# Linear attention and a routed expert layer on eight cores: a new order of projections, norms, q and k, and the last token's steps moved

### What is the reference?

```python
# x: (4, 4096, 1024); 16 heads, 16 features per head, 64 values per head
def attn(x):
    q, k, v = x @ Wq.T, x @ Wk.T, x @ Wv.T          # per head 16, 16, 64
    f = lambda a: outer(ln(a), ln(a)) / 4           # 16 -> 256 features; ln over the 16
    o = causal_linear_attention(f(q), f(k), v)      # chunks of 64, running state sum f(k) v
    z = sum(f(q) * cumsum(f(k)))
    return (o / (z + 1e-10)) @ Wo.T

def ffn(x):                                         # one expert per sequence
    last = x[:, -1, :]
    sel = argmax(softmax(gelu(last @ Wp1 + bp1) @ Wp2 + bp2))
    h = gelu(x @ W1[sel] + b1[sel])
    return x + 0.3 * ((h @ W2[sel] + b2[sel]) @ Wo + bo)

x = layernorm(x + attn(x))
x = layernorm(ffn(x))
```

### Which lines change?

In the first pass the projection of q and k of the next chunk is issued ahead of v of the present one, and the state is one chunk behind v. The 17 columns of the last token's features are turned at chunk 24 (`RT0`) and no longer after the pass. The last token's output leaves the output banks and goes through the transpose banks, in four parts, and is divided once, on one partition. Its router steps go from iterations 0 to 3 to iterations 1 to 5. In the iterations kq moves between the two halves of the output, the second qfT ahead of the second half of wo, and norm1 behind that qfT on ScalarE. The indices are read, and the weight gathers start, one iteration later; the first block of transposes is issued at row block 10 and not 8; GpSimd's additions of the bias wait for all norms and then come four at a time. Seven small constant loads become one, and the load of wk goes from four parts to two.

```diff
-T_ORDER = [("kq", 0), ("qfT", 0), ("qfT", 1), ("rt", 0)] ...
+T_ORDER = [("kq", 0), ("qfT", 0), ("qfT", 1), ("kq", 1)]
+RT_1 = {1: [("ro", 0), ("ro", 1)], 2: [("rt", 1)], 3: [("rt", 3)], 4: [("rt", 5)]}
+RT_2 = {1: [("ro", 2), ("ro", 3)], 2: [("rt", 2)], 3: [("rt", 4)], 4: [("rt", 6)]}
 # GpSimd
-                if i == 4:
+                if i == 5:
                     eng.wait_ge(s["idx"], 1)
...
+            eng.wait_ge(s["p_ps"], p_o(NO - 1, 1) + 1)
+            eng.wait_ge(s["x1"], NO)
             for i in range(NO):
-                eng.wait_ge(s["x1"], i + 1)
...
-                if i >= 4:
-                    eng.wait_ge(s["var2"], i - 3)
+                if i >= 4 and i % 4 == 0:
+                    eng.wait_ge(s["var2"], i)
                 eng.tensor_tensor(xb[i % 4], vx[i][:, 0:1024], BO, ALU.add).then_inc(s["xb"], 1)
 # SyncE
-            for off, nm, n in ((C_GB, "gamma", 16), (C_GB + 16, "beta", 16), (C_M, "cmask", 1), (C_BP2, "bp2", 8)):
-                eng.dma_start(CF[:, off:off + n], d[nm].broadcast_to([128, n])).then_inc(s["cst"], 16)
-            for off, nm, n in ((C_XL, "xl", 8), (C_WP2, "wp2", 8), (C_BP1, "bp1", 1)):
-                eng.dma_start(CF[:, off:off + n], d[nm]).then_inc(s["cst"], 16)
+            eng.dma_start(CF[:, C_GB:C_GB + 58], d["cst"]).then_inc(s["cst"], 16)
-                if i == 8:
+                if i == 10:
...
                     transposes(0)
 # TensorE, first pass
             begin()
+            qk(2)
+            state(0)
             for ci in range(2, 2 * NO):
-                project(ci)
+                if ci != LAST and ci + 1 < 2 * NO:
+                    qk(ci + 1)
...
+                if ci == RT0:
...
+                v_proj(ci)
+                if ci == LAST:
+                    qk(ci + 1)
+                if ci < 2 * NO - 1:
+                    state(ci - 1)
-                state(ci - 2)
 # TensorE, output iterations
                 output(i, 0)
+                if 0 < i < NO - 2:
+                    kq(i + 2)
                 output(i, 1)
-                if i == 0:
-                    kq(1)
-                elif i + 2 < NO:
-                    kq(i + 2)
                 if i + 1 < NO:
                     scores(i + 1, 0)
                     scores(i + 1, 1)
+                if i == 0:
+                    kq(2)
+                elif i == 1:
+                    router_out(0)
+                    router_out(1)
+                elif i in (2, 3, 4):
+                    router(2 * i - 3)
                 if i > 0:
                     wo(i - 1, 0)
                 oT(i)
                 if i + 1 < NO:
                     qfT(i + 1, 0)
                     scores(i + 1, 2)
                     scores(i + 1, 3)
+                    qfT(i + 1, 1)
-                if i in (1, 2, 3):
-                    router(2 * i)
+                if i == 1:
+                    router_out(2)
+                    router_out(3)
+                elif i in (2, 3, 4):
+                    router(2 * i - 2)
                 if i > 0:
                     wo(i - 1, 1)
-                else:
-                    router_out(0)
-                    router_out(1)
-                if i + 1 < NO:
-                    qfT(i + 1, 1)
-                if i == 0:
-                    kq(2)
-                if i in (0, 1, 2):
-                    router(2 * i + 1)
 # ScalarE, output iterations
-                if i >= 3:
-                    norm1(i - 3)
...
                     scores(i + 1, 2)
                     scores(i + 1, 3)
+                    qfT(i + 1, 1)
...
+                if i >= 3:
+                    norm1(i - 3)
                 if i >= 2:
                     std1(i - 2)
 # VectorE: the first half's bank is freed by itself, the last token divided once
-                                     p01[:].rearrange("p (a n) -> p a n", n=512)[:, :, 0:455], ALU.mult, ALU.add)
+                                     p01[:].rearrange("p (a n) -> p a n", n=512)[:, :, 0:455], ALU.mult,
+                                     ALU.add).then_inc(s["sfree"], 1)
...
-                    divide(pp[0], 1, olast[:, 0:512], 2)
-                    divide(pp[1], 1, olast[:, 512:1024], 3)
+                    if half == 0 and i == 2:
+                        last_outputs()
+                    if half == 0 and i in (3, 4):
+                        router(2 * i - 4)
```

More of the change, by code:

```diff
@@ L29 @@
 HEAD = [POS.index(p) for p in range(H)]
[L32 to L39, removed]
+C_SC, C_ME, C_MO, C_OMM, C_EPS, C_EPS4 = 0, 1, 2, 4, 5, 6
+C_M8, C_GB, C_XL, C_WP2, C_BP1, C_BP2, C_M, C_B1, C_B2 = 8, 268, 300, 308, 316, 317, 325, 326, 342
+C_E8, C_ONE, C_N = 350, 358, 486
+T_ORDER = [("kq", 0), ("qfT", 0), ("qfT", 1), ("kq", 1)]
+RT_1 = {1: [("ro", 0), ("ro", 1)], 2: [("rt", 1)], 3: [("rt", 3)], 4: [("rt", 5)]}
+RT_2 = {1: [("ro", 2), ("ro", 3)], 2: [("rt", 2)], 3: [("rt", 4)], 4: [("rt", 6)]}
+for _i in range(NO):
     T_ORDER += [("kq", _i + 2)] if _i + 2 < NO else []
+    T_ORDER += RT_1.get(_i, [])
     T_ORDER += [("oT", _i)]
[L42 to L45, removed]
+    T_ORDER += [("qfT", 2 * _i + 2), ("qfT", 2 * _i + 3)] if _i + 1 < NO else []
+    T_ORDER += RT_2.get(_i, [])
 T_AT = {u: n for n, u in enumerate(T_ORDER)}
@@ L57, in q_n, with v_n @@
     return ci if ci <= LAST else ci + 1
+RT0 = 24
+def v_n(ci, w):
+    return 2 * ci + w + (1 if ci >= RT0 else 0)
 def p_o(i, half):
-    return half if i == 0 else 3 * i + 1 + half
+    return half if i == 0 else 3 * i - 1 + half
 def p_wo(i):
-    return 3 * i + 6 if i < NO - 1 else 49
+    return 3 * i + 4 if i < NO - 1 else 47
 def p_out(i):
-    return 50 + i
+    return 48 + i
 def g_h(st, ft):
@@ L90, in build_nc @@
     for name, shape in [
[L91 to L94, removed]
+        ("xo", [NO, 128, 1024]), ("xw", [NO, 128, 1024]), ("xres", [T // 2, D]), ("cst", [128, 58]),
+        ("wq", [128, 2048]), ("wk", [128, 2048]), ("wv", [128, 8192]), ("wo", [128, 8192]),
+        ("wp1", [128, 1024]),
         ("W1", [E * 1024, F]), ("W2", [E * F, D]), ("b1", [E * 128, 16]), ("b2", [E * 128, 8]),
@@ L149, in build_nc @@
         kf = [FQ[:, 2176 * i:2176 * (i + 1)] for i in range(2)]
-        qf = [XR[:, 0:2048].bitcast(BF16)[:, 0:2176]] + [kf[i % 2] for i in range(1, NO)]
+        q8 = [XR[:, 0:2048].bitcast(BF16)[:, 2048 + 128 * i:2176 + 128 * i] for i in range(3)]
+        q8 += [kf[i % 2][:, 2048:2176] for i in range(3, NO)]
+        qf = [XR[:, 0:2048].bitcast(BF16)[:, 0:2048]] + [kf[i % 2][:, 0:2048] for i in range(1, NO)]
         xb = [FQ[:, 0:4096].bitcast(F32)[:, 1024 * i:1024 * (i + 1)] for i in range(2)]
@@ L164, in build_nc @@
         STOT = X1T[:, 2600:3900]
-        olast = OSB[0:1, 1024:2048]
+        rol = WP[0:1, 12288:14368].bitcast(F32)
+        olast = WP[0:1, 14368:15392]
         iod = X1T[:, 0:256].bitcast(I32)
@@ L280, in _ @@
                                            bass.IndirectOffsetOnAxis(ap=idx[:, 24:25], axis=0)).then_inc(s["bias"], 16)
[L281 to L289, removed]
+                if 5 <= i < 9:
+                    load_w1(2 * i - 10)
+                    load_w1(2 * i - 9)
+                for f in {10: range(0, 3), 11: range(3, 6), 12: range(6, 9), 13: range(9, 13), 14: range(13, 16)}.get(i, ()):
+                    load_w2(f)
                 if i == 14:
-                    for f in range(14, 16):
-                        load_w2(f)
                     eng.wait_ge(s["t_ps"], T_AT["kq", 10] + 1)
@@ L309, in _ @@
         def _(eng):
-            for j in range(4):
-                eng.dma_start(wstage[0][:, 512 * j:512 * (j + 1)],
-                              d["wk"][:, 512 * j:512 * (j + 1)]).then_inc(s["wk%d" % j], 16)
-            for off, nm, n in ((C_GB, "gamma", 16), (C_GB + 16, "beta", 16), (C_M, "cmask", 1), (C_BP2, "bp2", 8)):
-                eng.dma_start(CF[:, off:off + n], d[nm].broadcast_to([128, n])).then_inc(s["cst"], 16)
-            for off, nm, n in ((C_XL, "xl", 8), (C_WP2, "wp2", 8), (C_BP1, "bp1", 1)):
-                eng.dma_start(CF[:, off:off + n], d[nm]).then_inc(s["cst"], 16)
+            for j in range(2):
+                eng.dma_start(wstage[0][:, 1024 * j:1024 * (j + 1)],
+                              d["wk"][:, 1024 * j:1024 * (j + 1)]).then_inc(s["wk%d" % j], 16)
+            eng.dma_start(CF[:, C_GB:C_GB + 58], d["cst"]).then_inc(s["cst"], 16)
             eng.wait_ge(s["v_ps"], 2)
@@ L373, in qk @@
                 n = q_n(ci)
+                eng.wait_ge(xsem[ci % NX], 16 * (ci // NX + 1))
+                if ci == NO:
+                    eng.wait_ge(s["wqc"], 4)
                 if n >= 2:
@@ L447, in _ @@
                     ins.then_inc(s["qk_ps"], 1)
-                state(ci - 2)
+                if ci == RT0:
+                    eng.wait_ge(s["v"], 2 * RT0 - 2)
+                    eng.wait_ge(s["qf_last"], 1)
+                    for c in range(17):
+                        src = qfl[:, 128 * c:128 * (c + 1)] if c < 16 else qfl8
```

(106 more changed lines are left out.)

46 lines of the change are left out of this document (15 added, 31 removed).

### Where does the old version spend its time?

The page is one execution under the profiler, slowest core; times in us unless marked ns, Lnnn a source line. Parts: engine busy times, 40 slices in busy tenths (PEclk is TensorE's granted clock), DMA queues, the critical chain, the costliest instruction groups (busy, mean ns, idle before and its releaser), DMA issues.

```text
span 684.7 us, 12577 instructions; the slowest of 8 cores (665.1 to 684.7 us)
## 1 busy us (share of the span) xinstructions
PE 613.8 (90%) x4283; PEld 313.3 (46%) x4283; DVE 337.9 (49%) x774; ACT 305.3 (45%) x474; POOL 147.2 (21%) x203
## 2 busy tenths in 40 slices
PE   0699999999996996888788889999999999999995
PEld 0355555445554563445444434444444444444442
DVE  5186887788898476576665740016001600160006
ACT  0233333655556565676566365115323542253224
POOL 4000110222123222644545700004000500050000
PEclk9999999999997698999999989999999999999998
DMA  8963493332003001599576730302030304030003
GB/s 142 150 116 58 62 157 46 47 47 40 9 3 123 1 3 35 122 184 151 145 127 126 130 98 1 62 0 94 1 61 1 123 1 62 1 123 1 1 0 154
DMA packets 33293, 48.03 MB, mean 70 GB/s; under 512 B 19648, under 2 KB 19664, under 8 KB 32848
## 3 DMA queue, kind: packets, MB, share of 16 engines
q0 software_dynamic: 9136, 23.09, 21.7%
q1 hardware_dynamic: 24096, 24.15, 13.1%
HBM read 57.71 MB, written 8.39 MB: 97 GB/s over the span
## 4 chain that ended last, share of the span: by engine, by line
PE 69%; DVE 8%; ACT 8%; issue 4%; DMA 4%; DVEq 3%; SPq 2%; another core or an unknown queue 2%; ACTq 0%
PE p L674 16%; PE p L649 14%; PE p L414 13%; PE p L686 7%; PE p L378 5%; PE p L530 3%; DMA cf<-bp 3%; ACT qfT L759 3%; PE p L429 2%; PE p L512 2%; ACT att L769 2%; DVE st L1091 1%; SPq L327 1%; PE p L482 1%
## 5 line engine op out<-in xcount | busy, mean ns | idle before, releaser
L1189 DVE SCALAR_TENSOR_TENSOR xr<-p,feat 128x1024 f32<-128x1024 f32 x8 | 9.8, 1225 | 212.3 <-PE p L686 212.3
L649 PE MATMUL p<-x1T,wproj 128*128 128x512 bf16 x512 | 111.8, 379 | 0.8 <-ACT wo_h L856 0.8
L674 PE MATMUL p<-wo_h,pre 128*128 128x512 bf16 x512 | 111.2, 379 | 0.0
L414 PE MATMUL p<-wproj 128*128 128x512 bf16 x480 | 108.5, 379 | 0.0
L649 PEld LDWEIGHTS p<-x1T,wproj 128*128 128x128 bf16 x512 | 49.8, 98 | 62.0 <-issue 2.5
L674 PEld LDWEIGHTS p<-wo_h,pre 128*128 128x128 bf16 x512 | 50.1, 98 | 60.4
L414 PEld LDWEIGHTS p<-wproj 128*128 128x128 bf16 x480 | 47.0, 98 | 53.7
L707 ACT CAST vx<-p 128x512 bf16<-128x512 f32 x64 | 37.4, 589 | 68.1 <-PE p L414 65.8
L246 POOL TENSOR_SCALAR_AFFINE_SELECT att<-att 128x512 bf16<-128x512 bf16 x64 | 43.2, 695 | 92.9 <-ACT att L769 92.6
L856 ACT ACTIVATE wo_h<-p,cf 128x512 bf16<-128x512 f32 x64 | 42.5, 687 | 43.5 <-PE p L649 43.5
L865 ACT ACTIVATE xn<-p,cf 128x512 bf16<-128x512 f32 x32 | 22.0, 687 | 88.5 <-PE p L674 88.5
(11 more groups left out here) (187 smaller groups left out, 800.5 us busy)
## 6 DMA issues: line engine op xcount, KB each, us to landing
xr<-xres SPq DMA_DIRECT2D x16, 512.0 KB
out<-qfT SPq DMA_DIRECT2D x15, 512.0 KB, 2.7
wproj<-xo POOLq DMA_DIRECT2D x16, 256.0 KB, 6.4
wproj<-xw POOLq DMA_DIRECT2D x16, 256.0 KB, 3.8
wproj<-wv POOLq DMA_DIRECT2D x4, 512.0 KB, 17.6
wo_h<-wo POOLq DMA_DIRECT2D x1, 2048.0 KB, 19.4
xn<-wo POOLq DMA_DIRECT2D x2, 1024.0 KB, 13.6
pre<-wk SPq DMA_DIRECT2D x4, 256.0 KB, 4.9
```

The source lines that it names most:

```text
L414: ins = eng.matmul(vb[n % 3], x[:, 128 * k:128 * (k + 1)], wv3[:, k, 512 * w:512 * (w + 1)], start=(k == 0), stop=(k == 7))
L649: ins = eng.matmul(g, W1E[:, 2048 * k + 128 * ft:2048 * k + 128 * (ft + 1)], x1t3[:, k, :], start=(k == 0), stop=(k == 7))
L674: ins = eng.matmul(g, W2E[:, 1024 * f + 128 * dt:1024 * f + 128 * (dt + 1)], HSB[:, 512 * f:512 * (f + 1)], start=(f == 0), stop=(f == 15))
```

### How long did it take before?

| | |
|---|---|
| time, median of 3 runs | 687.82 us (685.6 to 696.73) |
| the profiled execution's own time | 686.37 us |
| its span on the slowest core | 684.7 us |
| spans of the eight cores | 665.1 to 684.7 us |
| TensorE busy | 613.8 us (90%) |
| VectorE busy | 337.9 us (49%) |
| ScalarE busy | 305.3 us (45%) |
| GpSimd busy | 147.2 us (21%) |

### What was predicted before the run?

TensorE was taken to bound the first pass and expert stage, the return order of small results the output iterations between. Terms 3 + 3 + 9 + 3 + 4 + 4 - 2 = 24 us off 686.4 gave some 662, predicted 660 us, range 643 to 673.

### What happened to the run time?

New time over old: 1.011, so slower.

The changed kernel takes 693.78 us (median of four runs, 693.25 to 694.81), the kernel before 686.71 us. The ratio is 1.011, 95% interval 1.0075 to 1.0145: slower by 1.1%. Times are medians of all runs of a kernel, while ratios compare only runs in which neither die was held up at a lower granted clock; e8_norm1_back has just one such run (694.88 us), so no ratio is given for it.

What follows compares the result with a forecast made beforehand.

Steps and rivals of the forecast that it cites:

- 9 of the 11.1 us: Output iterations: hiding the copy of the second query transpose saves 9 us of TensorE's 11.1 us waits for such copies.
- The prediction's own counter-case: Output loop: last-token steps in in-order queues, gathers and transposes crowd residual loads; six stalls, 690 us; slower 0.05, within 2% 0.11.
- The residual wait of 4.6 us in iteration 4: Iteration 4: the residual wait behind the router's VectorE chain, now spread out, gives back 3 of 4.6 us.
- The pass's end: End of the first pass: v between the last two updates removes most of a 2.7 us wait; 3 us with neighbours.
- The clock, 3 us: Around the first pass's end: with the gap closed the granted clock falls less, returning 3 of 6.5 us.
- The loop's end: End of the output loop: GpSimd's additions wait until all rows are normalised, saving 4 of a 4.8 us wait.
- The guess of 4 us for kq and the constants: Earlier kq copies and merged constant loads: 4 us saved, a guess without a profile row.

Runs made afterwards that it cites:

- e8_norm1_back: Changed kernel with the last token's steps, gathers and first transposes put back, and norm1 again ahead of the output transpose on ScalarE: 693.86 us.

### Why was the prediction wrong?

It forecast 660 us from a sum of 24 us of gains; the kernel became slower, 693.78 us against 686.71 us.

The main cause is the new order of work inside an output iteration: kq between the two output halves, the second query transpose ahead of the second half of the output projection, norm1 behind that transpose on ScalarE. With that order alone put back, and all the rest of the change kept, the kernel took 682.49 us, 0.9916 of the time before (0.988 to 0.9951) and 11.3 us less than the changed kernel.

- **The step that failed: "the second query transpose now precedes the second half of the output projection, which hides the copy: 9 of the 11.1 us."** The copy is hidden, and TensorE no longer waits for it. But other waits end next. On each chip the loop is slower on one die than on the other. On the faster die an undisturbed iteration rose from 8.6 to 9.0 us: the second query transpose and the wait of 0.70 us for its copy had left VectorE time for the residual and ScalarE time to empty the transpose banks; now TensorE waits 0.64 us for the bank that still holds the output transpose, 0.29 us for the residual and 0.16 us ahead of the output projection. On the slower die, where the 11.1 us was read, such an iteration did get shorter (about 10.3 to 9.5 us), but over the loop its slowest core waits more than it saved: against the kernel with the order alone put back, 10.8 us less for the copies, but 13.1 and not 7.5 us for the residual, 5.7 and not 1.3 us for the division, and 9.1 and not 2.2 us at the query transposes. The sum took a wait away and never asked which wait ends next. The Trainium skill says in "Perfetto Trace Analysis", section "Optimization Strategy", that a gap which repeats over a stretch can mean too few buffers. The trace fits that: the 0.64 us recur in every undisturbed iteration, at a bank of the two that all transposes share; but the old order did without this wait with the same two banks, and no run gave the transposes a third.
- **The largest single part was not in the sum at all:** norm1 moved 4.2 us later in its iteration (9.2 us after its start, not 5.0). It releases the residual loads, and ahead of the load of row block 10 four transposing transfers stand in the queue. Issued later, beside the weight gathers, they took 10.4 us and not 5.5, and iteration 12 took 17.6 us in the mean of the cores; it is 10.2 us with the order put back and 9.6 us before. That is 7.4 of the 15.4 us that the order cost in the mean up to the first expert matmul, and 3.5 of 9.7 us on the slower die. The prediction's own counter-case, gathers and transposes that crowd the residual loads up to 690 us, named this mechanism and blamed the indices' later place for it; it was given 0.05 for slower by over 2% and 0.11 for little change. With the order put back the indices stayed late and the stall was all but gone.
- **The residual wait of 4.6 us in iteration 4, "3 of 4.6".** Spreading the last token's steps did not pay: iterations 0 to 6 took 85.5 us and not 79.8. With the order back and the steps left spread they take 81.0 us, with the steps back as well 79.5 us, so the new place of the steps costs about 1.5 us there, and the order the rest.
- **The pass's end, 3 us.** Right in kind: the first output iteration starts 1.4 us earlier in the mean (212.3 and 213.7 us), and 1.6 to 2.3 us earlier in the kernels with parts put back.
- **The clock, 3 us.** Nothing came back. From 210 us on TensorE was busier (8.49 us of ten, 5.53 before), but the thin stretch at the pass's end was still there just ahead of it (2.78 of 5 us busy), and the granted clock was 0.50 and 0.55 in the two slices (0.68 and 0.50 before), so still mostly the 1.2 GHz level.
- **The loop's end, 4 of 4.8 us.** GpSimd's additions left VectorE's way, and the wait ahead of the last output projection went. It came back as 4.2 us at the first expert matmuls, which wait for ScalarE's last norms. Behind these stands the last residual load, which norm1 releases; on the slowest core it landed only after 12.86 us. From the first expert matmul to the end the cores took 294.5 us in the mean, 296.8 before: 2.3 us, not 4.
- **The guess of 4 us for kq and the constants** was never shown by a row; no run isolates it.

With the order, the last token's steps, the gathers and the transposes all put back, the kernel with the rest of the change (the first pass, the constants, earlier small query features and first kq copies, GpSimd's additions) took 681.97 us, 0.9931 of the time before (0.9887 to 0.9974). Those terms of the forecast had the right sign together; by themselves they were not run.

### What carries over to other kernels?

Before a wait is counted as a gain, write down which other releases arrive during it; what is saved is the distance to the next one, here less than nothing. When an operation moves later on its engine, follow what its end releases as far as the transfers, and look at what stands ahead of them in that queue. Compare an iteration only with one on a die of the same speed: here the same new order made it longer on one die and shorter on the other. A stall that shows itself at a transfer need not have its cause there: moving the transposes, the load behind them or the last token's steps alone only moved it about (707.8, 694.0 and 694.5 us).

### What did the runs show of the hardware?

Transposing transfers from SBUF to SBUF slow down sharply beside gathers: four of 256 KB each took 5.5 us to issue mostly ahead of the gathers, 10.4 us beside W2's, and up to 22 us on one core each of two other kernels (11.6 to 18 us on the other cores there). Four plain copies of the same rows, beside the same gathers, took 2.5 us.

The two dies of one program can differ steadily with hardly any difference in granted clock. In the profile of the kernel before, the cores of die 0 took about 10.3 us for an iteration and those of die 1 about 8.5 us (medians of their spans 680.8 and 670.2 us, clock 0.970 and 0.967). Which die is the slower one goes with the chip and not with the kernel: on one chip the kernel before ended later on die 0 (681.5 and 671.2 us, medians over its runs), on two others on die 1 (670.5 and 681.3 us, 672.6 and 682.7 us). With the order put back alone, which ran on the last of these, die 1 is the slower one too (664.2 and 678.5 us). So there the change less its order took 8.4 us off the faster die and 4.2 us off the slower one, and the slower one sets the time.

ScalarE shows where the difference sits: its copy of kq, before, core 3 of the slower die, in iterations 7 and 9:

```profile
302.46 0.91 ACT L753 COPY kq<-p 128x896 bf16<-128x896 bf16 x1 [3.50 <-remote]
...
321.43 0.91 ACT L753 COPY kq<-p 128x896 bf16<-128x896 bf16 x1 [1.68 <-PE p L465]
```

TensorE's last transpose for them ended at 300.49 and 321.29 us, so the copy starts 1.97 us behind it in the one and 0.14 us in the other. In the first GpSimd issued two gathers (299.37 and 300.61 us), in the second none. The same holds over the loop: on the cores of the slower die the copy started 1.3 to 3.0 us behind in iterations 5 to 8 and 10 to 13, all with gathers, and about 0.15 us behind in iterations 1 to 4 and 9, without; on the faster die it was 0.15 us in all of them, gathers or not. So in this kernel the delay is there only while GpSimd issues gathers. Why one die has it and the other not is open.
